# Four stacked graph layers on one core: buffers at multiples of 64 bytes, skip-3 batches in groups of three, and the diffusion loop's rows turned by VectorE blocks and DMA

## The edit

Every buffer that the helper `sb` allocates starts at a multiple of 64 bytes (a filler of 32 bytes goes before it where it would not). For p = 3 the LSTM's 8 groups of 2 batches become 6 groups of 3, 3, 3, 3, 2 and 2 (510 or 340 columns). In the diffusion loop TensorE's four transposes of a batch are gone: VectorE transposes the batch's rows in 32x32 blocks within SBUF, SyncE issues 16 DMAs that bring the blocks to their places, and ScalarE and VectorE split the result from SBUF. In w, the product with the lo part of Ms leaves out the last 128 of its 384 columns for k = 2.

```diff
+        UNIT, LINE = 32, 64
         def sb(ctx, name, shape, dt=f32, side=None):
+            at = nc.sbuf_top // UNIT * UNIT if side == "right" else -(-nc.sbuf_base // UNIT) * UNIT
+            if at % LINE:
+                ctx.enter_context(nc.sbuf_tensor(name + "_line", [P, UNIT // 4], f32, side=side))
             return ctx.enter_context(nc.sbuf_tensor(name, shape, dt, side=side))
...
-                self.CB = {1: 1, 2: 2, 3: 2, 4: 4}[p]
-                self.CC = self.CB * self.W
-                self.ITERS = B // self.CB // 2
+                self.sizes = {1: [1] * 8, 2: [2] * 4, 3: [3, 3, 2], 4: [4, 4]}[p]
+                self.ITERS = len(self.sizes)
...
+            STREAM = 32
+            BLOCKS = P // STREAM
+            turned = [H[:, KI * 4 + s].rearrange("p (b t j) -> p b t j", b=BLOCKS, t=NT) for s in range(2)]
+            raw = [H[:, KI * 4 + 2 + s] for s in range(2)]
+            MOVES = 16 * BLOCKS * BLOCKS
...
             def _(sp):
+                def move(q, s):
+                    sp.wait_ge(s_turned[s], q + 1)
+                    if not isinstance(q, int) or q > 0:
+                        sp.wait_ge(s_ylo, KB * (2 * q + s - 2) + 1)
+                    for a in range(BLOCKS):
+                        for b in range(BLOCKS):
+                            sp.dma_start(raw[s][b * STREAM:(b + 1) * STREAM, a * P:(a + 1) * P],
+                                         turned[s][a * STREAM:(a + 1) * STREAM, b].rearrange("p t j -> p (t j)")).then_inc(s_moved[s], 16)
...
                 def y(q, s):
                     pe.wait_ge(ln.ready[s], q + 2)
-                    for t in range(NT):
-                        last = nc.tensor.transpose(bank[3 * s][:, t * P:(t + 1) * P], XN[s][:, t], ident[:])
-                    last.then_inc(s_y, 1)
                     aggregate(bank[3 * s + 1][:], HN[s], PT).then_inc(s_y, 1)
                     aggregate(bank[3 * s + 2][:], HN[s], P2T).then_inc(s_y, 1)
...
                         for k in range(KB):
-                            last = products(bank[6 + t % 2][:, 0:KI * D], (Y[s][k][0][:, cols], Y[s][k][1][:, cols]),
-                                            (Ms[0][:, k].rearrange("p i d -> p (i d)"), Ms[1][:, k].rearrange("p i d -> p (i d)")),
-                                            k == 0, k == KB - 1)
+                            m_hi, m_lo = (part[:, k].rearrange("p i d -> p (i d)") for part in Ms)
+                            rounded = (KI - 1 if k == KB - 1 else KI) * D
+                            nc.tensor.matmul(out, Y[s][k][0][:, cols], m_hi, start=(k == 0), stop=False)
+                            nc.tensor.matmul(out[:, 0:rounded], Y[s][k][0][:, cols], m_lo[:, 0:rounded], start=False, stop=False)
+                            last = nc.tensor.matmul(out, Y[s][k][1][:, cols], m_hi, start=False, stop=(k == KB - 1))
...
                 def y_hi(q, s):
+                    act.wait_ge(s_moved[s], MOVES * (q + 1))
+                    if not isinstance(q, int) or q > 0:
+                        act.wait_ge(s_w, NT * (2 * q + s - 1))
+                    nc.scalar.activation(Y[s][0][0][:].rearrange("p (t a j) -> p t a j", t=NT, a=BLOCKS),
+                                         raw[s].rearrange("p (a t j) -> p t a j", t=NT, a=BLOCKS), ACT.Copy).then_inc(s_yhi, 1)
...
+                def blocks(q, s):
+                    dve.wait_ge(ln.xn_ready[s], q + 1)
+                    if not isinstance(q, int) or q > 0:
+                        dve.wait_ge(s_moved[s], MOVES * q)
+                    nc.vector.transpose(turned[s], XN[s][:].rearrange("p t (b j) -> p b t j", b=BLOCKS)).then_inc(s_turned[s], 1)
...
                 def quad(g, more):
...
                     y_lo(q + 1, 1)
+                    if more:
+                        blocks(q + 2, 0)
                     w_out(q + 1, 0, 1)
+                    if more:
+                        blocks(q + 2, 1)
                     w_out(q + 1, 1, 1)
...
                         y_lo(2 * g + 2, 1)
+                        blocks(q + 3, 0)
...
+                    if more:
+                        blocks(q + 3, 1)
```

More of the change, by code:

```diff
@@ L1028, in __init__ @@
                 self.W = N // p
-                self.CB = {1: 1, 2: 2, 3: 2, 4: 4}[p]
-                self.CC = self.CB * self.W
-                self.ITERS = B // self.CB // 2
+                self.sizes = {1: [1] * 8, 2: [2] * 4, 3: [3, 3, 2], 4: [4, 4]}[p]
+                assert 2 * sum(self.sizes) == B
+                self.ITERS = len(self.sizes)
                 self.GC = 3 + 4 * (p - 1)
@@ L1048, in done, with cc, batches, covering @@
                 return self.steps0 + self.p * i + t
-            def view(self, buffer):
-                return buffer[:, 0:self.CC].rearrange("p (b w) -> p b w", b=self.CB)
+            def cc(self, i):
+                return self.sizes[i] * self.W
+            def batches(self, i, s):
+                first = 2 * sum(self.sizes[:i]) + s * self.sizes[i]
+                return first, first + self.sizes[i]
+            def covering(self, b):
+                return max(2 * i + s for i in range(self.ITERS) for s in range(2) if self.batches(i, s)[0] <= b)
+            def view(self, buffer, i):
+                return buffer[:, 0:self.cc(i)].rearrange("p (b w) -> p b w", b=self.sizes[i])
             def columns(self, h, i, t, s):
                 p = self.p
-                return h[:, bass.ds((2 * i + s) * self.CB, self.CB), t:t + (self.W - 1) * p + 1:p]
+                return h[:, slice(*self.batches(i, s)), t:t + (self.W - 1) * p + 1:p]
         spans = []
@@ L1127, in split_x @@
                     n = w.done(i, t)
-                    hi, lo = (w.view(part) for part in slot(w, i, t, s))
+                    hi, lo = (w.view(part, i) for part in slot(w, i, t, s))
                     x = w.columns(H, i, t, s)
                     if t == 0 and w.before:
-                        last = (2 * i + s + 1) * w.CB // w.before.CB - 1
+                        last = w.before.covering(w.batches(i, s)[1] - 1)
                         for stream in range(2):
@@ L1165, in beside_p3 @@
                         pool.wait_ge(s_Q, STEPS + 1)
[L1166 to L1169, removed]
+                        scaled(0)
+                    if k + 1 < KB:
+                        scaled(k + 1)
+                    elif k + 1 < KB + 2 * STEPS:
+                        (sums if (k + 1 - KB) % 2 else multiples)((k + 1 - KB) // 2)
                 pool.sem_inc(s_xhi[0], 1)
@@ L1231, in turn @@
                             wx = (WihT[0][:, w.p - 1, g * P:(g + 1) * P], WihT[1][:, w.p - 1, g * P:(g + 1) * P])
-                            last = products(bank[4 * s + g][:, 0:w.CC], wx, (x[0][:, 0:w.CC], x[1][:, 0:w.CC]), True, t == 0)
+                            last = products(bank[4 * s + g][:, 0:w.cc(i)], wx, (x[0][:, 0:w.cc(i)], x[1][:, 0:w.cc(i)]), True, t == 0)
                             if t == 0:
@@ L1237, in turn @@
                                 wh = (WhhT[0][:, w.p - 2, g * P:(g + 1) * P], WhhT[1][:, w.p - 2, g * P:(g + 1) * P])
-                                products(bank[4 * s + g][:, 0:w.CC], wh, (hs[s][0][:, 0:w.CC], hs[s][1][:, 0:w.CC]),
+                                products(bank[4 * s + g][:, 0:w.cc(i)], wh, (hs[s][0][:, 0:w.cc(i)], hs[s][1][:, 0:w.cc(i)]),
                                          False, True).then_inc(s_mm[s], 1)
@@ L1254, in gate_out @@
                     out = gate_g[s] if g == G_ else bank[4 * s + g]
-                    nc.scalar.activation(out[:, 0:w.CC], bank[4 * s + g][:, 0:w.CC], ACT.Tanh if g == G_ else ACT.Sigmoid,
+                    nc.scalar.activation(out[:, 0:w.cc(i)], bank[4 * s + g][:, 0:w.cc(i)], ACT.Tanh if g == G_ else ACT.Sigmoid,
                                          bias=lstm_bias[:, 4 * (w.p - 1) + g:4 * (w.p - 1) + g + 1]).then_inc(s_gate[s], 1)
@@ L1259, in tanh_cell @@
                     act.wait_ge(s_cell[s], w.done(i, t) + 1)
-                    nc.scalar.activation(th[s][:, 0:w.CC], cell[s][:, 0:w.CC], ACT.Tanh).then_inc(s_th[s], 1)
+                    nc.scalar.activation(th[s][:, 0:w.cc(i)], cell[s][:, 0:w.cc(i)], ACT.Tanh).then_inc(s_th[s], 1)
                 def turn(w, i):
@@ L1285, in new_cell @@
                     done = 4 + w.gates(i, t)
-                    c_, i_, f_, g_ = (v[:, 0:w.CC] for v in (cell[s], bank[4 * s + I_], bank[4 * s + F_], gate_g[s]))
+                    c_, i_, f_, g_ = (v[:, 0:w.cc(i)] for v in (cell[s], bank[4 * s + I_], bank[4 * s + F_], gate_g[s]))
                     if t == 0:
@@ L1299, in new_h @@
                     dve.wait_ge(s_th[s], w.done(i, t) + 1)
-                    o_ = w.view(bank[4 * s + O_])
+                    o_ = w.view(bank[4 * s + O_], i)
                     out = w.columns(H, i, t, s) if t == w.p - 1 else o_
-                    nc.vector.tensor_tensor(out, o_, w.view(th[s]), ALU.mult).then_inc(s_hf[s], 1)
```

(54 more changed lines are left out.)

## What the kernel has to compute

```python
# layer L1: windows of p nodes through an LSTM, for p = 1, 2, 3, 4, each on the result of the one before
for p in range(1, MAX_SKIP + 1):
    nw = Tv // p
    wins = h[:, :nw * p, :].reshape(Bv * nw, p, Hd)
    last = _lstm_last(Wih[p - 1], Whh[p - 1], bih[p - 1], bhh[p - 1], wins)
    idx = jnp.arange(nw) * p + (p - 1)
    h = h.at[:, idx, :].set(last.reshape(Bv, nw, Hd))

# layer L2: eight Euler steps
def euler_step(h, _):
    ax = jnp.einsum('nm,bmd->bnd', adj_mx, h)
    f = alph * 0.5 * (ax - h) + h @ w_eff - h + x0
    return (h + dt * f, None)
h, _ = jax.lax.scan(euler_step, h, None, length=N_STEPS)

# around each layer
h = jnp.maximum(_layernorm(x, axis=-1), 0.0)
x = x + layer(h)
```

## The kernel as it stood

| | |
|---|---|
| median of 3 runs | 1189.49 us (1188.83 to 1190.69) |
| profiled execution | 1187.71 us, span 1185.9 us |
| TensorE matmul busy | 1156.3 us (97%), 5486 instructions |
| VectorE busy | 657.1 us (55%) |
| ScalarE busy | 568.1 us (48%) |
| GpSimd busy | 413.8 us (35%) |
| granted TensorE clock | 0.995 of full speed |

### Its profile

How to read it: one execution, slowest core, us unless ns; L and a number is a source line. 1 busy time by engine, 2 the same in 40 slices (tenths; PEclk the granted TensorE clock), 3 DMA queues, 4 the chain that set the end, 5 groups by cost and what they waited for, 6 DMA issues and landing times. The chain is left out here.

```text
span 1185.9 us, 16182 instructions
## 1 busy us (share of the span) xinstructions
PE 1156.3 (97%) x5486; PEld 954.4 (80%) x5486; DVE 657.1 (55%) x1519; ACT 568.1 (48%) x1069; POOL 413.8 (35%) x451
## 2 busy tenths in 40 slices
PE   8999899999999999998999999999999999999998
PEld 7784478877877998776988889888788888888886
DVE  5867767765566777767554534545343443443332
ACT  5878545537877676655322312312344244243231
POOL 4763122297658996507511112214301001010000
PEclk8999999999999999999999999999999999999999
DMA  8000000000000000000000000000000100100001
GB/s 338 1 1 1 0 1 0 0 1 1 1 1 1 1 1 1 1 1 36 1 1 0 0 0 0 0 1 32 1 1 1 36 0 0 35 0 9 27 1 36
DMA packets 11958, 16.82 MB, mean 14 GB/s; under 512 B 769, under 2 KB 9730, under 8 KB 11010
## 3 DMA queue, kind: packets, MB, share of 16 engines
q1 hardware_dynamic: 11618, 15.99, 3.8%
q10 hardware_dynamic: 288, 0.16, 0.0%
HBM read 11.95 MB, written 4.19 MB: 14 GB/s over the span
## 5 line engine op out<-in xcount | busy, mean ns | idle before, releaser
L180 POOL CAST HN_hi<-XN 128x512 fp32r<-128x512 f32 x62 | 38.0, 613 | 525.8 <-ACT XN L172 387.3
L1255 ACT ACTIVATE bank<-bank,lstm_bias 128x512 f32<-128x512 f32 (+1 forms) x180 | 108.5, 609 | 38.9 <-PE bank L58 37.6
L172 ACT ACTIVATE XN<-X,shift,rstd 128x128 f32 (+1 forms) x256 | 104.8, 483 | 5.9 <-DVE shift L164 5.7
L182 POOL TENSOR_TENSOR HN_lo<-XN,HN_hi 128x512 fp32r<-128x512 f32 x62 | 80.8, 1304 | 5.0
L56 PE MATMUL bank<-lstm_x_hi,WihT_hi 128*128 128x512 f32 (+1 forms) x208 | 78.9, 379 | 2.4 <-DVE lstm_hs_lo L1309 1.7
L1140 POOL TENSOR_TENSOR lstm_x_lo<-H,lstm_x_hi 128x512 fp32r<-128x512 f32 (+1 forms) x60 | 76.1, 1269 | 4.9
L58 PE MATMUL bank<-lstm_x_hi,WihT_lo 128*128 128x512 f32 (+1 forms) x208 | 76.5, 368 | 0.0
L57 PE MATMUL bank<-lstm_x_lo,WihT_hi 128*128 128x512 f32 (+1 forms) x208 | 76.5, 368 | 0.0
L1967 DVE SCALAR_TENSOR_TENSOR H_lo<-bank,H_hi 128x512 fp32r<-128x512 f32 x64 | 44.3, 692 | 43.1 <-ACT H_hi L1897 43.0
L1665 DVE TENSOR_TENSOR H<-bank,bias_w 128x384 f32<-128x384 f32 x64 | 35.7, 558 | 57.8 <-PE bank L58 57.8
L1536 ACT ACTIVATE Z_hi<-H 128x512 fp32r<-128x512 f32 x16 | 10.1, 633 | 113.9 <-DVE H L1665 113.9
(11 more groups left out here) (320 smaller groups left out, 3385.2 us busy)
## 6 DMA issues: line engine op xcount, KB each, us to landing
out_dram<-X SPq DMA_DIRECT2D x16, 256.0 KB, 2.3
X<-x_dram SPq DMA_DIRECT2D x3, 1024.0 KB, 11.2
H<-adj_dram SPq DMA_DIRECT2D x4, 256.0 KB, 4.5
X<-x_dram SPq DMA_DIRECT2D x2, 512.0 KB, 7.3
AT_raw<-adjT_dram SPq DMA_DIRECT2D x1, 1024.0 KB, 15.1
adj<-adj_dram SPq DMA_DIRECT2D x1, 1024.0 KB, 17.0
Wih_raw<-L_WihT_dram SPq DMA_DIRECT2D x1, 1024.0 KB, 18.9
adj<-adjT_dram SPq DMA_DIRECT2D x1, 1024.0 KB, 4.9
```

The source lines that it names most:

```text
L172: last = nc.scalar.activation(XN[s][:, t], X[:, bass.ds(2 * of + s, 1), t].rearrange("p a f -> p (a f)"), ACT.Relu, bias=shift[:, s, t:t + ...
L182: eng.tensor_tensor(HN[s][1][:], XN[s][:], as_f32(HN[s][0][:]), ALU.subtract).then_inc(ln.ready[s], 1)
L1255: nc.scalar.activation(out[:, 0:w.CC], bank[4 * s + g][:, 0:w.CC], ACT.Tanh if g == G_ else ACT.Sigmoid, bias=lstm_bias[:, 4 * (w.p - 1) + ...
```

## Measured

The kernel needs nearly the same time, 0.47% less.

The changed kernel takes 1184.74 us (median of 6 runs, 1182.11 to 1186.24) against 1189.79 us of the kernel before on the same chip (6 runs): 5.05 us less, a ratio of 0.9953 with a 95% interval of 0.9939 to 0.9968. The prediction was 1178 us. The profiled execution took 1182.11 us, its span is 1180.3 us.

The account below looks back on a forecast made before the run. The prediction took TensorE to bound the diffusion loop and summed 1189.5 - 7.0 (transposes) - 3.7 (lo product) - 1 (skip-3 waits) - 2 (alignment) + 2 (entry and delayed evacuations) to about 1178 us, range 1168 to 1187.

Parts of the forecast that it names:

- The gains that were forecast: Whole kernel: 7.0 us from transposes, 3.7 from the lo product, about 1 from skip-3 waits, 2 from alignment.
- What leaves TensorE leaves the time: Diffusion loop: TensorE is busy for all of 20.00 us, so work removed there saves time unless a new wait replaces it.
- 7.0 us for 16 turns by transposes: Diffusion loop: a batch's turn by four transposes costs TensorE 0.44 us; 16 batches give 7.0 us.
- 3.7 for 16 shortened w: Diffusion loop's w: the lo product loses 128 columns, 64 times at 58 ns, 3.7 us.
- 16 DMA issues, about 7.4 us, are mostly hidden: Diffusion loop: 16 issues per batch, about 7.4 us of some 17, started about a w and a half ahead.
- the case that was feared: Diffusion loop: moves land late in every batch, TensorE waits about 2 us for each of 16, near 1208 us; slower 0.08.
- At the loop's entry the first move has no lead; I charge 2 us: Diffusion loop's entry: the first move without lead, with a few delayed evacuations, costs 2 us.
- between the evacuations: Diffusion loop: a VectorE transpose per batch, on an engine with room, stands between evacuations that free w's two banks.
- The alignment, 2 us, an estimate with little behind it: Mainly the LSTM's operands: 512 columns take 0.23 us instead of 0.213, partly the buffers' place; gain counted as 2 us.
- The skip-3 groups move nothing on TensorE, about 1 us of waits: LSTM skip 3: columns and cost per column stay the same; fewer steps may spare about 1 us of waits.

## Afterwards

### Why the prediction named the right gains and missed the size

The change made the kernel 5.05 us faster (1189.79 to 1184.74 us); the forecast was 11.5 us. The gains were there, larger than forecast, and one stretch took most of them back: the entry of the diffusion loop, where the new path has no lead. With the first two batches turned by TensorE again, and VectorE's transposes moved out of the way of its evacuations there, the same kernel took 1170.71 us. So the entry cost about 14 us (14.0 between the two times, 13.7 in the entry's own stretch, 31.8 against 18.1 us), and that is the main cause of the small result. The gains that were forecast, 13.7 us, would hardly have covered the 13.4 that the entry lost; that the kernel got faster at all is owed to gains larger than forecast, and in part to luck, as the size for the buffers' place was little more than a guess.

Below, w is the product of a batch's rows with the nine matrices Ms, 36 matmuls a batch, and the entry reaches from the loop's first matmuls to the end of the first w.

- **"What leaves TensorE leaves the time": right.** From the end of the first w to the last layer, TensorE took 245.1 us before and 233.9 after. Of the 11.2 us, 1.0 is the buffers' place, since the kernel before with the 64-byte starts alone took 244.1 there. That leaves 10.1 for the transposes and the shortened product; the forecast was 7.0 us for 16 turns by transposes and 3.7 for 16 shortened w, of which this stretch holds 14 and 15: 7.0 x 14/16 + 3.7 x 15/16 = 9.6 us. The 256-column product starts the next matmul 0.12 us later (576.91 to 577.03 us) instead of about 0.175 for 384 columns.
- **"16 DMA issues, about 7.4 us, are mostly hidden": right in the loop.** Each issue took 0.63 us and not 0.46, so 16 take 10.1 us, in a loop that takes about 16 us a batch (233.9 us for the last 15). Even so, TensorE was busy for all of the 231 us after the entry: the case that was feared, moves late in every batch and 1208 us, did not come.
- **"At the loop's entry the first move has no lead; I charge 2 us": the step that failed.** The entry took 18.4 us before and 31.8 after, 13.4 us more, although it lost two turns of TensorE (0.9 us by the forecast's price). Three things were missed. The two first moves follow each other on SyncE's queue, so that ScalarE took up the first batch 11.4 us after the first issue and the second 10.2 us later (557.42 and 567.58 us). VectorE works in order: the banks of the first batch's w were emptied only after the second batch was split, at 571.38 us, so TensorE waited 3.5 us for the split of the first batch and then 5.8 for the banks. And after each wait TensorE ran w at half its clock (granted clock 0.74 over the 26 us from 556 to 582), 384 columns in 0.32 us instead of about 0.175, 18 and 15 matmuls in 5.7 and 4.8 us that would take 3.0 and 2.6 at full clock, 4.9 us in all. The waits of 9.3 us and these 4.9, less the 0.9, make 13.3 of the 13.4. The issues are the pace, not the transport: with half of them on ScalarE's queue for the first two batches, the first batch was taken up 6.7 us after the first issue instead of 11.4, and the kernel took 1181.43 us.
- **The new transposes "between the evacuations": right as a risk, at the entry alone.** With TensorE turning the first two batches, but VectorE's order as it was, the kernel took 1175.22 us and TensorE still waited 2.9 us behind a transpose that itself waited for ScalarE's layer norm. With the order changed as well that wait is gone: 4.5 us between the two runs. The new order without TensorE's transposes was not run, so what it would give by itself is open.
- **"The alignment, 2 us, an estimate with little behind it": the gain was there, larger than forecast and in another place.** The kernel before with the 64-byte starts alone took 1184.82 us against 1189.35, 4.5 us less; the changed kernel without them took 1192.91, slower than the kernel before. Alone they give about as much as the whole change measured. The forecast put it mainly in the LSTM; but 3.5 us of it lie in the last layer, which fell from 368.1 to 364.6 us, while skip 3 of the LSTM took 0.5 us longer with them in both comparisons.
- **"The skip-3 groups move nothing on TensorE, about 1 us of waits": too small.** Skip 3 fell from 75.5 to 73.1 us, and stood at 76.0 with the starts alone, so the regrouping gave 2.9 us (75.5 to 72.6, also 2.9, without the 64-byte starts). Per column the matmuls cost nearly alike, as forecast: 0.230 us for 510, 0.45 ns a column, and 0.156 for 340, 0.46. Which waits went is not shown.

Sum with measured terms: 1189.8 - 4.5 (starts) - 10.1 (loop) - 2.9 (skip 3) + 13.4 (entry) = 1185.7 us, against 1184.74.

The Trainium skill, page "DMA: Bandwidth & Descriptors", section "Issuing engines are not separate DMA queues", says that issuing on several engines saves only the time it takes to initiate a DMA, usually small relative to the DMA itself. The first half agrees with the run on two queues; the second does not hold here for DMAs of 16 KB, since each takes 0.63 us to issue and has landed 1.8 us after its issue, and 16 in a row take 10.1 us. The page "TensorE: Matmul & The Clock Gate", section "What's actually happening", of the same Trainium skill has TensorE's clock fall to 1.2 GHz after idle time; the trace agrees, with matmuls 0.32 us apart after waits of 3.5 and 5.8 us.

What stays open: how much of the difference between 8.2 us for the 64-byte starts on top of the rest and 4.5 alone is the clock of single runs, and which access pays for the place. Not every buffer does: the first layer's AhT went from 32 bytes off to 64 and its matmuls stayed 0.233 to 0.234 us apart, and the 340 and 510 columns of skip 3 got slower by 3 ns a matmul.

### What to carry to other kernels

Price a path that replaces an engine's work by many small DMAs twice: once for its throughput in the loop, and once for its latency at the loop's entry, where the issues of all streams line up on one queue and every in-order engine behind them stands still. Keep the old path for the first turn if its engine has nothing better to do there; here that alone was worth 9.5 us. After moving an operation into an in-order engine's queue, look at what stands behind it and at what it waits for itself.

### What was not expected of the hardware

- A matmul with a moving operand of 512 contiguous float32 columns started the next one 0.233 us later where the operand stood 32 bytes off a multiple of 64, and 0.229 to 0.230 where it stood on one (WqT in the last layer, x and hs in the LSTM). On the same LSTM buffers it was the other way with fewer columns: 340 stood 0.153 us apart 32 bytes off and 0.156 on the multiple, 510 stood 0.227 and 0.230. The last layer's S3, read in four pieces of 128 columns, stayed at 0.227.
- A DMA of 32 rows of 512 bytes within SBUF cost its queue 0.63 us to issue, more than the 0.46 us of a load of 256 KB from DRAM in the same kernel.
- The wait of 3.5 us was followed by 18 matmuls at the lower granted clock, 5.7 us instead of about 3.0, so that the clock cost 2.7 us more on top of the wait.
